# Attention stacks of 96 rows instead of 128 for the 32-wide heads of an eight-core transformer kernel

**Profile.** The page is one execution under the profiler, slowest core; times in us unless marked ns, Lnnn a source line. Parts: engine busy times, 40 slices in busy tenths (PEclk is TensorE's granted clock), DMA queues, the critical chain, the costliest instruction groups (busy, mean ns, idle before and its releaser), DMA issues.

```text
span 619.8 us, 11637 instructions; the slowest of 8 cores (599.0 to 619.8 us)
## 1 busy us (share of the span) xinstructions
PE 551.6 (89%) x4102; PEld 457.7 (74%) x4102; DVE 377.6 (61%) x831; ACT 315.3 (51%) x800; POOL 312.6 (50%) x399
## 2 busy tenths in 40 slices
PE   4899999867799999999999999888797798788997
PEld 2677778754699989887888778566785497457985
DVE  5888885667644363465454555663569658965442
ACT  3699994566331223545433634652368636853221
POOL 5741005501669999665255537122202996114995
PEclk9999999986988888888888999999799699959999
DMA  8391301692055547776583793700048438702440
GB/s 241 116 181 30 109 2 40 196 256 72 2 155 168 166 150 202 233 186 165 165 231 101 178 262 111 200 2 1 17 137 235 153 106 220 223 1 69 141 165 34
DMA packets 38104, 84.00 MB, mean 136 GB/s; under 512 B 4256, under 2 KB 19232, under 8 KB 38048
## 3 DMA queue, kind: packets, MB, share of 16 engines
q1 hardware_dynamic: 38048, 83.28, 46.8%
HBM read 70.15 MB, written 13.11 MB: 134 GB/s over the span
## 4 chain that ended last, share of the span: by engine, by line
PE 61%; DVE 13%; issue 6%; ACT 6%; DMA 6%; POOL 5%; SPq 2%; POOLq 0%; ACTq 0%; DVEq 0%
PE in L420 10%; PE in L421 9%; PE in L422 9%; PE turn L1451 7%; PE mix L1486 7%; POOL w_low L819 5%; PE score L1435 4%; ACT probs L904 3%; DVE score L1130 2%; PE score L1423 2%; PE in L1486 2%; DMA scratch_q_l<-chunk_parts 2%; DVE probs L1133 2%; PE mix L1492 1%; SPq L712 1%
## 5 line engine op out<-in xcount | busy, mean ns | idle before, releaser
L819 POOL TENSOR_TENSOR w_low<-w_raw,w_high 128x256 fp32r<-128x256 f32 x336 | 250.7, 779 | 92.4 <-DVE w_high L1030 88.2
L814 POOL TENSOR_SCALAR w_high<-w_raw 128x1024 fp32r<-128x1024 f32 (+1 forms) x50 | 50.4, 1007 | 198.8 <-PE in L422 124.1
L1121 DVE TENSOR_REDUCE neg_max<-score 128x1 f32<-128x512 f32 x128 | 85.7, 683 | 39.7 <-PE score L1435 31.4
L904 ACT ACTIVATE probs<-score,neg_max 128x512 f32<-128x512 f32 x128 | 90.1, 714 | 37.3 <-DVE neg_max L1121 37.2
L1451 PE MATMUL turn<-ident,probs 128*128 128x128 f32 x560 | 91.6, 290 | 10.0 <-ACT probs L904 9.1
L1451 PEld LDWEIGHTS turn<-ident,probs 128*128 128x128 f32 x560 | 72.2, 148 | 26.8 <-ACT probs L904 14.5
L914 ACT ACTIVATE turned<-turn 128x512 f32<-128x512 f32 x105 | 63.8, 607 | 41.0 <-PE turn L1451 40.6
L1486 PE MATMUL mix<-turned,v 128*32 128x128 f32 (+2 forms) x608 | 51.5, 369 | 7.3 <-DVE mixed L1164 4.4
L904 ACT ACTIVATE probs<-probs,neg_max 128x256 f32<-128x256 f32 x96 | 47.8, 500 | 17.1 <-DVE neg_max L1133 17.0
L1435 PE MATMUL score<-k_stack,q_stack 128*128 128x512 f32 x128 | 46.5, 449 | 1.2 <-DMA q_stack<-scratch_q_l 1.2
L1486 PEld LDWEIGHTS mix<-turned,v 128*32 128x32 f32 (+1 forms) x608 | 28.0, 128 | 23.1 <-issue 7.8
(11 more groups left out here) (184 smaller groups left out, 1408.3 us busy)
## 6 DMA issues: line engine op xcount, KB each, us to landing
w_raw<-in_weights SPq DMA_DIRECT2D x82, 512.0 KB, 5.9
k_stack<-scratch_k_l SPq DMA_DIRECT2D x14, 512.0 KB, 7.8
scratch_k_l<-chunk_parts SPq DMA_DIRECT2D x8, 512.0 KB, 3.6
scratch_q_l<-chunk_parts SPq DMA_DIRECT2D x8, 512.0 KB, 3.8
q_stack<-scratch_q_l SPq DMA_DIRECT2D x14, 256.0 KB, 7.3
k_stack<-scratch_k_l SPq DMA_DIRECT2D x24, 128.0 KB, 5.1
k_stack<-scratch_k_l3c SPq DMA_DIRECT2D x16, 128.0 KB, 3.5
bias_row<-in_bias_rows SPq DMA_DIRECT2D x5, 256.0 KB, 5.7
```

The lines of the kernel that those rows point to most:

```text
L814: nc.gpsimd.tensor_scalar(high, src, 1.0, 1.0, ALU.mult, ALU.mult).then_inc(w_high, 1)
L819: ins = nc.gpsimd.tensor_tensor(low[:, at_part], src[:, at_part], raw(high)[:, at_part], ALU.subtract)
L904: ins = nc.scalar.activation(probs[:, u % PROB_SLOTS, e * st.keys:(e + 1) * st.keys], src[:, e * st.keys:(e + 1) * st.keys], ACT.Exp, scal ...
L1121: nc.vector.tensor_reduce(neg_max[:, u % MAX_SLOTS, 0:st.unit_tiles], s, AX.X, ALU.max, negate=True).then_inc(maxed, 1)
```

**Old kernel.**

| what | value |
|---|---|
| time, median of 2 runs | 628.23 us (625.33 to 631.13) |
| profiled execution: its time, the span of its slowest core | 621.79 us, 619.8 us |
| spans of the 8 cores | 599.0 to 619.8 us |
| busy on that core: TensorE matmul, VectorE, ScalarE, GpSimd | 551.6, 377.6, 315.3, 312.6 us |
| moved by DMA on that core | 84.00 MB, mean 136 GB/s |
| granted TensorE clock, mean of a core | 0.915 (the slowest core) to 0.971 |
| chain that ended last, by engine | PE 61%, DVE 13%, issue 6%, ACT 6%, DMA 6%, POOL 5% |

**Task.**

```python
q = (x @ q_w + q_b).reshape(B, LQ, H, HD).transpose(0, 2, 1, 3)
k = (ctx @ k_w + k_b).reshape(B, LK, H, HD).transpose(0, 2, 1, 3)
scores = jnp.einsum('bhqd,bhkd->bhqk', q, k) * scale      # masked in all three
attn = jax.nn.softmax(scores, axis=-1)
out = jnp.einsum('bhqk,bhkd->bhqd', attn, v)
```

**Change tried.** The stacks of the 32-wide heads keep three of the four blocks of 32 rows: (high, high, low) of q beside (high, low, high) of k. The low-by-low product is no longer added. Each chunk's stack is loaded with three transfers for a half instead of four, the semaphore counts follow, and the score matmul contracts over rows 0 to 95. The stacks that are made on the chip still write 128 rows.

```diff
 def second_stack_count(which, st, c):
-    return late + 16 * 4 * sum(s.head_dim == 32 and (which, s.name, c % 2) not in SPREAD for s in upto)
+    return late + 16 * 3 * sum(s.head_dim == 32 and (which, s.name, c % 2) not in SPREAD for s in upto)
 def stack_count(which, st, c):
-                    total += 16 * {16: 8, 32: 4, 64: 2}[s.head_dim]
+                    total += 16 * {16: 8, 32: 3, 64: 2}[s.head_dim]
 def stack(kind, st, c):
                     parts = (0, 0, 1, 1) if kind == "q" else (0, 1, 0, 1)
+                    products = 4 if st.head_dim == 16 else 3
...
-                            for s in range(4):
+                            for s in range(products):
                                 sp.dma_start(dst[32 * s:32 * s + 32, b * 1024:(b + 1) * 1024].rearrange("r (j n) -> r j n", j=4),
                                              src[parts[s], b].rearrange("(j r) n -> r j n", r=32)
...
-                                ins = nc.tensor.matmul(bank[:, e * ROWS:(e + 1) * ROWS], qs[:, b:b + P], ks[:, a:a + ROWS],
+                                ins = nc.tensor.matmul(bank[:, e * ROWS:(e + 1) * ROWS], qs[0:96, b:b + P], ks[0:96, a:a + ROWS],
                                                        start=True, stop=True)
```

**Effect.** Faster: a run takes 1.2% less time than it did.

On the chip of the first comparison the kernel took 619.38 us (median of 11 runs) against 625.52 us before (10 runs); the ratio is 0.9882 with a 95% interval of 0.9827 to 0.9936, so 4 to 11 us faster. The ratio compares only runs in which no die was slowed by a lower clock, of which the kernel after has three, so it is not the quotient of the two medians (0.990). Run again on another chip, where the kernel before takes 609.1 us, it gave 0.9936 (0.9911 to 0.9962). Both intervals hold 0.991 to 0.9936, that is 4 to 5.5 us. The forecast was 3 us: right in its direction, too small.

A forecast was written before the change was run, and what follows sets the result against it. The kernel was taken to wait for its stacks where 32-wide stages' scores begin; 0.5 us (k0), 2.8 (q1) and 0.5 (l3c) made 3.8, discounted to about 3, giving 625 us, 618.5 to 631 in 8 of 10 cases.

The forecast's parts named there:

- Where it acts: Start of 32-wide stages' scores: matmul price unchanged, 16 loads fewer; about 7 us of TensorE's stack waits directly reachable, mostly l1.
- a little less to reach the end: about 3 us: Whole kernel: of 3.8 us saved in l1 and l3c, about 3 us remain, since VectorE and ScalarE pace units behind.
- The terms of the sum: Waits for stacks: 0.5 us off k0's 2.3, about 2.8 off q1's 4.1, and l3c's 0.5, making 3.8 us.
- l1's sum: In l1, q1's wait: store issued 0.9 us earlier, landing 1.5 sooner, one load fewer 0.4; about 2.8 us off 4.1.
- The way to the other side: TensorE leaving 128 rows: 0.09 us gap at two moves for each of 48 score pairs, 8.6 us; time 633 us.

**Why the forecast had the direction and missed the size.**

The main cause: the loads of the stacks (the operands of the score matmuls, fetched from a scratch in HBM) stood in l1, the first stage with 32-wide heads, in front of what TensorE and VectorE waited for, and a quarter of them is gone. TensorE's waits for stack loads in l1 fell from 5.4 us to 1.6 on the mean core, and l1's stretch (60 instructions of VectorE, from its last copy into the on-chip stack to the middle of l1's units) from 22.7 us to 18.9. With the six loads alone, the contraction left at 128 rows, the kernel ran at 0.9910 of the time before (0.9884 to 0.9937); with the 96 rows alone, all loads kept, at 1.0019 (0.9987 to 1.0052).

**Where it acts: right.** The forecast said that the score matmuls keep their price and that the gain is in the waits for the stacks, most of it in l1. Two score matmuls took 0.48 us before and after.

**The step that failed: "a little less to reach the end: about 3 us".** The forecast summed 3.8 us for l1 and l3c and took some off, since VectorE and ScalarE pace the units right behind. Almost nothing was taken off. With the loads cut in l1 alone and 128 rows kept, l1's stretch lost 3.3 us (22.7 to 19.4) and the mean core's span 3.1 (603.4 to 600.3). With the full change l1's stretch lost 3.8 us, and the whole kernel lost 4.3 us in the mean of cores at a like clock on the first chip and 4 us in the mean core's span on another (603.4 to 599.3), where the full change ran at 0.9936 (0.9911 to 0.9962). VectorE did not hold the gain back, because it was itself waiting behind the same loads: through the scores for the stacks (7.5 us before, 5.4 after on the slowest cores), and on five of the eight cores for weights that SyncE issues after the loads of q1, the second chunk of queries. The landing of these weights moved up by 3.5 us.

**The terms of the sum.** One was wrong, others were too small, and that l1's sum came near is in part luck.
- The store of q1 (the projected parts of l1's second chunk of queries, on their way to the scratch) was to go out 0.9 us earlier, for two issues fewer ahead of it. It did not move: it left 0.4 to 0.5 us before VectorE's last copy into the q stack, before and after, since it waits for the parts of q1. SyncE had been free for it 0.05 to 0.56 us earlier before, and 0.86 to 1.36 us earlier after.
- It was to land 1.5 us sooner; it landed 2.0 us sooner (7.6 to 5.5). With the fourth loads shrunk from 128 KB to 16 KB but still issued it landed after 6.2 us, l1's stretch took 20.0 us, and the kernel ran at 0.9949 (0.9932 to 0.9966). With all six loads it landed after 5.3 to 6.3 us in five kernels. So the bytes count for most of l1's gain, and what the saved issues add, 0.1 to 1.1 us of l1's stretch, is not settled. The Trainium skill (page "DMA: Bandwidth & Descriptors", section "Queues, rings and completion order") says that each DMA engine consumes a ring's descriptors in order, which agrees with a store that lands sooner when two of the loads issued ahead of it are gone; no run here separates the loads ahead of the store from those behind it.
- One load fewer before the first half of q1 was to give 0.4 us; that half landed 0.6 us sooner behind the store. So the 0.9, 1.5 and 0.4 us of the forecast were 0, 2.0 and 0.6, and their sums lie close together only because the errors cancel.
- The wait for q1 was to shrink by 2.8 us and that for k0, the first chunk of keys, by 0.5; in the mean of the cores they shrank by 3.2 (4.3 to 1.1) and 0.6 (1.1 to 0.5).
- The loads of l3c were put at 0.5 us and those of l3s at nothing. With six loads in l1 alone the kernel ran at 0.9969 (0.9954 to 0.9984) with 96 rows and 0.9960 (0.9934 to 0.9987) with 128, against 0.9936 and 0.9910 with six loads everywhere. By the mean core's span l3s and l3c give 1.1 us with 96 rows, which is within the noise, and 1.8 with 128, which is not.

**The way to the other side: wrong in its mechanism.** It was a gap at each change of the number of rows, 8.6 us in all. Score matmuls and transposes alternate in l1; first before, then after:

```profile
123.94 0.48 PE L1429 MATMUL score<-k_stack,q_stack 128*128 128x256 f32 x2
124.27 0.60 PE L1451 MATMUL in<-ident,probs 128*128 128x128 f32 x4
```

```profile
123.41 0.48 PE L1430 MATMUL score<-k_stack,q_stack 96*128 96x256 f32 x2
123.73 0.60 PE L1452 MATMUL in<-ident,probs 128*128 128x128 f32 x4
```

The transposes start 0.33 and 0.32 us behind the scores. There is no gap. If the 96 rows cost anything it is little: the mean core's span is 0.1 to 1.1 us longer with them in three pairs of kernels that differ in nothing else, two of them across two chips, and each difference is within two standard errors. The granted clock of l3c's first half falls with them.

**What stays open.** The first comparison gave 0.9882, 7.4 us of its 625; its traces show 4.3 us. The second gave 3.9 us. The two intervals overlap from 0.991 to 0.9936, and what more than that the first chip showed is not explained. Its traces show one thing that can move the time as much as the change does: from about 175 us some cores spent 160 us at a granted clock of 0.81 (on the slowest core before, TensorE was busy for 160.8 of these 163.1 us). Four cores did so before and all eight after, and the four before took 616.6 us in the mean against 603.4 of the others, which is the mean of a core on the other chips. Whether this accounts for the rest is not shown. Nor was it tried where in l3s and l3c the 1 to 2 us arise.

**What to carry to other kernels.**

When transfers share one queue in a fixed order, what a removed transfer gives is read at everything that is issued behind it, stores and weight loads included, and not only at the wait that carries its name. A queue's issue that already waits for data gains nothing from a shorter list ahead of it: look for what its last issue waited for before counting issues saved. And before taking a discount because another engine paces the work behind, see whether that engine waits for the same queue.

**What the runs showed of the hardware that was not expected.**

TensorE's granted clock went with the rows of the contraction, in each of three pairs of kernels that differ in these rows alone and on every chip. In the first half of l3c, the same units of scores, transposes and projections in every kernel, the clock was 1.00 on 23 of the 24 cores of the three kernels with score matmuls of 128 rows. With 96 rows it was 0.84 to 0.92 on 37 of the 40 cores of the other five, and 1.00 on the remaining three. It went down from 2.4 to 1.2 GHz for some microseconds of the stretch and up again, in one trace for 6.8 us after 14.9 us at 2.4 GHz in which the engine was busy for 12.1. The engine's busy time in the stretch was no less: 18.2 of 22.0 us with 96 rows against 17.4 of 21.7 with 128, in two kernels that differ in nothing else there. In l1 little of it shows: 0.86 to 0.95 with 128 rows and 0.84 to 0.91 with 96, in the mean of the cores. In l3c the two kernels took 34.4 and 35.3 us; on the whole kernel the price was 0.1 to 1.1 us of the mean core's span, which the noise does not tell from nothing. Why the rows should matter to the clock is not shown.

The time of one matmul did not depend on the rows: at full clock 0.48 us for the pair with 96 as with 128, and the median weight load was 190 ns for both. The Trainium skill (page "TensorE: Matmul & The Clock Gate", section "Part 2: What happens when you issue a matmul") says that a weight load's time goes by its columns and that the number of rows does not matter; the trace agrees for the single instruction, and the clock is where the rows still showed.
